# The key mask of two cross-attentions: from an addition on VectorE to a product of length one on TensorE

## The chip, the cores and the metric

The kernel runs on one core of one Trainium2 chip. The metric is the device time of one execution in microseconds (us), the median of several runs. Engine names are those of the profile: PE is the matrix engine TensorE, PEld its weight loads, DVE is VectorE, ACT is ScalarE, POOL is GpSimd, SP is SyncE.

## The reference, cut to what matters

Four layers run one after the other over `x` of shape (4, 512, 512): a gated memory layer, two equal cross-attention layers (L1 and L2, other weights), and a decoder layer. Of L1 and L2 this part matters:

```python
q = layernorm(x, ln_q_g, ln_q_b) @ Wq * 64 ** -0.5      # 16 heads of 64
k, v = split(media @ Wkv)                               # 64 keys in each batch
sim = einsum('bhid,bhjd->bhij', q, k)
sim = where(media_mask[:, None, None, :], sim, finfo.min)
attn = softmax(sim, axis=-1)
x = x + tanh(attn_gate) * (einsum('bhij,bhjd->bhid', attn, v) merged @ Wo)
```

The mask has one byte for each batch and key, (4, 64), and is the same for all heads and all queries. After the attention each layer has a feed-forward part of its own.

## The kernel before, in words

All engines run their own program; semaphores order them. The phases follow one another: K0 (keys and values of all layers), G (layer L0), A1 and F1 (attention and feed-forward of L1), A2 and F2 (of L2), Q3, A3, C3, Ml, Mv (layer L3). The change touches the phases A1 and A2.

Numbers in fp32 are split into a high and a low part (`_hi`, `_lo`), each of type fp32r, and `mm3` makes one product out of three matmuls (hi by hi, hi by lo, lo by hi; lines 422 to 424). ACT writes the high part (`hi_copy`), DVE the low part (`lo_of`). Products land in `ring`, four banks of PSUM of 512 columns used in turn, or in `y_psum`, which gathers the output of a layer.

A phase A takes four batches of 512 tokens (four tiles `t` of 128) one after the other, three in a loop and the last written out, and the 16 heads in two halves of 8. The order on PE in a batch (`body` in `block.tensor`) is: S0, the scores of the first half, four tiles of 12 short matmuls of 128 columns into one bank each; Q1, the queries of the second half, 48 matmuls of 512 columns; TO0, transposes of the probabilities and the product with the values; TR, transposes of the normalised next batch; S1, the scores of the second half; W0, the output product of the first half, 48 matmuls of 512 columns; Q2, the queries of the next batch; TO1; W1. The last batch has no TR and no Q2. `a_layout` numbers these groups, and `group` makes PE wait until the group three before has left its bank (`operand_ready`). `Q` with `scores_end` given waits in one go until all four score tiles have left the ring: `pe.wait_ge(scores_copied, scores_end)`.

On DVE, `S` does for each tile: an addition of the scores from the ring and the mask `kbias` into `sc` (line 1496, which counts `scores_copied`), the maximum of each head (line 1500), the subtraction of the maximum (line 1502, which counts `scores_shifted`); ACT then takes the exponential (line 1027); `finish` of the tile before takes sum, reciprocal and product (lines 1486, 1488, 1490). So PE's Q1 can begin when the fourth addition is done. `kbias` holds for each of 128 partitions a copy of the mask of all batches, 0 or the lowest fp32 number.

C3, a smaller cross-attention without a mask, has the same steps on DVE without an addition: maximum straight from the ring (line 1718), subtraction from the ring into `csc` (line 1720). A3 adds its causal mask in PSUM by a matmul with the identity (line 731) behind the score product (line 729).

Of the kernel before, what the change touches and what calls it, by code (L numbers as in the profile page):

```python
# [8 lines left out]
F32 = mybir.dt.float32  # L9
F32R = mybir.dt.float32r  # L10
# [18 lines left out]
HEADS3 = 16  # L29
HD3 = 32  # L30
H3 = HEADS3 * T
FLT_MAX = 3.4028234663852886e38
SLOTS = 34
SLOTS_A = 16
STAGES = 3
PARAMS = ["L1_xattn_ln_q_g", "L1_xattn_ln_q_b", "L1_xattn_ln_ff_g", "L1_xattn_ln_ff_b",
# [27 lines left out]
def build(nc, t_in, out, phases):  # L64
    with ExitStack() as ctx:
        def sb(name, shape, dt=F32, stack=ctx):
            return stack.enter_context(nc.sbuf_tensor(name, shape, dt))
# [10 lines left out]
        ident = sb("ident", [P, P])  # L78
        par = sb("par", [P, len(PARAMS), KT])
        gates = sb("gates", [P, len(GATES)])  # L80
        kbias = sb("kbias", [P, B, M])

        mask8 = xn[:, 3, 384:384 + B * M // 4].bitcast(I32)
        types = xn[:, 3, 448:448 + 2 * B * T].bitcast(I32)
# [137 lines left out]
            d_ += n_xn.get(ph, 0)  # L222
            e_ += 0 if ph in ("K0", "Q3") else B * T

        copied0 = {"A1": 0, "A2": 8 * B, "C3": 16 * B}


        def a_layout(last):
# [190 lines left out]
        def _(pe):  # L419
# [9 lines left out]
            def group(n, k, *needs):  # L429


                pe.wait_ge(operand_ready, n + max(k - 3, *needs, -3))
# [5 lines left out]
            def cut(parts, *index):  # L438
                return [p_[index] for p_ in parts]
# [122 lines left out]
            def phase_A(l):  # L562
# [3 lines left out]
                def Q(h, n, m, k0, scores_end=None):  # L566

                    if scores_end is not None:
                        pe.wait_ge(scores_copied, scores_end)
                    for p in range(4):  # L570
                        if scores_end is None:
                            group(n, k0 + p, k0)
                        wq = [part.rearrange("p (k c) -> p k c", k=KT) for part in weights((f"wq{l}", 4 * h + p))]
                        for k in range(KT):
                            last = mm3(ring[:, (m + k0 + p) % 4, :], cut(wq, slice(None), k),
                                       cut(xT, slice(None), k), k == 0, k == KT - 1)
                        last.then_inc(psum_full, 1)

                def S(h, n, m, k0, q_end):
                    for t in range(T):  # L580
                        group(n, k0 + t, q_end)
                        for p in range(4):
                            last = mm3(ring[:, (m + k0 + t) % 4, p * P:(p + 1) * P],
                                       cut(qT, slice(None), p, slice(t * P, (t + 1) * P)),
                                       cut(kbd, slice(None), slice((4 * h + p) * P, (4 * h + p + 1) * P)), True, True)
                        last.then_inc(psum_full, 1)

                def TO(h, n, m, k0, s_end):
# [21 lines left out]

                def body(b, n, m, last):
                    at, _ = a_layout(last)
                    u0 = copied0[ph] + b * 8
                    kv = ("12".index(l) * B + b + 1) * 32
                    pe.wait_ge(k_loaded, kv)
                    S(0, n, m, at["S0"], 0)
                    pe.wait_ge(v_loaded, kv)
                    Q(1, n, m, at["Q1"], u0 + 4)
                    TO(0, n, m, at["TO0"], at["S0"] + 4)
                    if not last:  # L620
                        TR(ph, n + at["TR"], m + at["TR"], xn0[ph] + b + 2)
                    S(1, n, m, at["S1"], at["Q1"] + 4)
                    pe.wait_ge(x_done, xd0[ph] + b * T)
                    W(0, n, at["TO0"])
                    if not last:
                        pe.wait_ge(operand_ready, n + at["TR"] + 4)
                        Q(0, n, m, at["Q2"], u0 + 8)
                    TO(1, n, m, at["TO1"], at["S1"] + 4)
                    W(1, n, at["TO1"])
# [607 lines left out]
        def _(dve):  # L1237
            steps = {"base": 0, "n": 0}

            def step(ins):  # L1240

                ins.then_inc(dve_step, 1)
                steps["n"] += 1

            def settle():
                dve.wait_ge(dve_step, steps["base"] + steps["n"])
# [226 lines left out]
            def phase_A(l):  # L1473
# [5 lines left out]
                    for p in range(4):  # L1479
                        lo_of(qT[1][:, p, :], ring[:, (m + p) % 4, :], qT[0][:, p, :], n + p, 0.125)  # L1480

                def S(b, n, m):
                    def finish(t):
                        dve.wait_ge(act_out, n + t + 1)
                        pv = pr[:, t, :].rearrange("p (h k) -> p h k", k=M)
                        step(nc.vector.tensor_reduce(sm[:, t, :], pv, AX, ALU.add))
                        settle()
                        step(nc.vector.reciprocal(sm[:, t, :], sm[:, t, :]))
                        settle()
                        nc.vector.tensor_tensor(pv, pv, sm[:, t, :].unsqueeze(2).to_broadcast([P, 8, M]),  # L1490
                                                ALU.mult).then_inc(operand_ready, 1)

                    for t in range(T):
                        sv = sc[:, t % 2, :].rearrange("p (h k) -> p h k", k=M)
                        dve.wait_ge(psum_full, n + t + 1)
                        nc.vector.tensor_tensor(sv, ring[:, (m + t) % 4, :].rearrange("p (h k) -> p h k", k=M),  # L1496
                                                kbias[:, bass.ds(b, 1), :].to_broadcast([P, 8, M]),
                                                ALU.add).then_inc(scores_copied, 1)
                        dve.wait_ge(scores_copied, body.scores + t + 1)
                        step(nc.vector.tensor_reduce(mx[:, t, :], sv, AX, ALU.max))  # L1500
                        settle()
                        nc.vector.tensor_tensor(sv, sv, mx[:, t, :].unsqueeze(2).to_broadcast([P, 8, M]),
                                                ALU.subtract).then_inc(scores_shifted, 1)
                        if t:
                            finish(t - 1)
                    finish(T - 1)
# [5 lines left out]

                def body(b, n, m, last, prefetch):
                    at, _ = a_layout(last)
                    body.scores = copied0[ph] + b * 8
                    S(b, n + at["S0"], m + at["S0"])
                    Q(n + at["Q1"], m + at["Q1"])
                    TO(n + at["TO0"], m + at["TO0"])
                    if not last:
                        split_T(n + at["TR"])  # L1520
                    body.scores = copied0[ph] + b * 8 + 4
                    S(b, n + at["S1"], m + at["S1"])
                    if not last:
                        Q(n + at["Q2"], m + at["Q2"])
                    TO(n + at["TO1"], m + at["TO1"])
                    if prefetch:
                        norm(b + 2)
                    residual(b, gate, y0[ph] + b * 8 + 8)
# [299 lines left out]
            dve.wait_ge(zeroed, 1)  # L1828
            dve.wait_ge(consts_loaded, CONSTS)

            step(nc.vector.tensor_copy(kbias[:].rearrange("p b m -> p (b m)"), mask8.bitcast(U8)))
            settle()
            step(nc.vector.tensor_scalar(kbias[:], kbias[:], -1.0, FLT_MAX, ALU.add, ALU.mult))
            settle()

            step(nc.vector.tensor_scalar(vis[:].rearrange("p a t -> p (a t)"), types, 1, None, ALU.is_equal))
# [131 lines left out]
```

## Time and profile before

| | |
|---|---|
| time, median of 3 runs | 3526.99 us (3523.54 to 3528.64) |
| the profiled execution | 3523.82 us |
| its span, first to last instruction | 3522.0 us |
| PE busy | 2791.5 us (79%) |
| DVE busy | 1744.2 us (50%) |
| ACT busy | 841.0 us (24%) |
| POOL busy | 644.9 us (18%) |
| mean granted TensorE clock | 0.888 |

The durations below belong to the profiled execution, whose time is 3.17 us below the median. The granted clock is the share of full speed that TensorE was given: 1.00 stands for 2.4 GHz and 0.50 for 1.2 GHz, its two levels; a value between them is a mean over a stretch.

### The profile page before, as it was taken

The numbers are of one execution on the slowest core, as the hardware profiler recorded it, in microseconds if no ns is written. First come the engines' busy times: TensorE is split into PE (matmuls) and PEld (weight loads), VectorE is DVE, ScalarE is ACT, GpSimd is POOL, SyncE is SP. The second block draws the span as 40 slices with busy tenths as digits, with TensorE's granted clock in tenths as the row PEclk, the third lists the DMA queues.
The fourth block names the chain that finished last, engine by engine and source line by source line (L and its number), as shares of the span: only waits on it lengthen the run. The fifth ranks groups of instructions, "written<-read, shape, count | busy, mean of one in ns | idle before, by whom it ended". The sixth has DMA issues, their size and how long they took to land.

```text
span 3522.0 us, 40289 instructions
## 1 busy us (share of the span) xinstructions
PE 2791.5 (79%) x13042; PEld 2284.0 (65%) x13043; DVE 1744.2 (50%) x3710; ACT 841.0 (24%) x1767; POOL 644.9 (18%) x720
## 2 busy tenths in 40 slices
PE   4267578886999968886999979788888556899977
PEld 3256457775777757765777757577777444688866
DVE  3434566654333266654333276586667676422221
ACT  2112122221111022221111011175556122111111
POOL 5300200006000300024000310353334100400340
PEclk8667678898999988898999989899999777899989
DMA  5420000003000100012000133442222200200111
GB/s 202 185 78 12 29 19 24 24 30 90 0 0 2 47 24 24 24 57 63 1 0 3 45 96 113 146 146 89 83 83 81 72 24 26 62 0 0 42 48 48
DMA packets 128290, 188.67 MB, mean 54 GB/s; under 512 B 11776, under 2 KB 61568, under 8 KB 128192
## 3 DMA queue, kind: packets, MB, share of 16 engines
q1 hardware_dynamic: 72320, 105.94, 9.7%
q10 hardware_dynamic: 55744, 81.35, 6.5%
q8 instruction: 54, 0.88, 0.1%
q14 instruction: 44, 0.36, 0.0%
q0 software_dynamic: 128, 0.13, 0.0%
HBM read 132.85 MB, written 54.53 MB: 53 GB/s over the span
## 4 chain that ended last, share of the span: by engine, by line
PE 53%; DVE 15%; issue 11%; POOL 6%; ACT 2%; ACTq 0%; DVEq 0%; POOLq 0%; DMA 0%
PE ring L422 11%; PE ring L424 10%; PE ring L423 10%; PE y_psum L422 7%; PE y_psum L423 6%; PE y_psum L424 6%; POOL p L412 5%; PE ring L444 2%; DVE bst L1285 1%; DVE pT_lo L1261 1%; DVE xT_hi L1324 1%; DVE nt L1274 1%; DVE xT_lo L1326 1%; DVE xn L1311 1%; DVE mx L1718 1%
## 5 line engine op out<-in xcount | busy, mean ns | idle before, releaser
L399 POOL TENSOR_SCALAR wa_hi<-stage 128x512 fp32r<-128x512 f32 x154 | 103.2, 670 | 2426.4 <-PE ring L424 1769.9
L422 PE MATMUL ring<-xT_hi,wa_hi 128*128 128x512 f32 x764 | 316.7, 415 | 121.1 <-DVE sc L1496 51.9
L424 PE MATMUL ring<-xT_hi,wa_lo 128*128 128x512 f32 x764 | 310.3, 406 | 0.0
L423 PE MATMUL ring<-xT_lo,wa_hi 128*128 128x512 f32 x764 | 310.2, 406 | 0.0
L1550 DVE CAST hT_hi<-hf 128x512 fp32r<-128x512 f32 x128 | 55.4, 433 | 508.8 <-PE y_psum L424 479.0
L444 PE MATMUL ring<-ident,xn 128*128 128x128 f32 x528 | 88.4, 329 | 236.2 <-DVE xn L1311 81.3
L422 PEld LDWEIGHTS ring<-xT_hi,wa_hi 128*128 128x128 f32 x764 | 152.0, 199 | 161.3 <-DVE sc L1496 52.8
L444 PEld LDWEIGHTS ring<-ident,xn 128*128 128x128 f32 x528 | 76.4, 171 | 250.0 <-DVE xn L1311 83.0
L412 POOL TENSOR_TENSOR p<-p,rec 128x128 f32<-128x128 f32 (+3 forms) x256 | 184.2, 722 | 238.0 <-DVE rec L1658 235.8
L1065 ACT ACTIVATE hf<-ring 128x512 f32<-128x512 f32 x128 | 76.6, 599 | 596.9 <-PE ring L424 542.2
L401 POOL TENSOR_TENSOR wa_lo<-stage,wa_hi 128x512 fp32r<-128x512 f32 x154 | 208.7, 1355 | 12.8
L424 PEld LDWEIGHTS ring<-xT_hi,wa_lo 128*128 128x128 f32 x764 | 151.3, 198 | 34.9
L423 PEld LDWEIGHTS ring<-xT_lo,wa_hi 128*128 128x128 f32 x764 | 152.4, 199 | 33.0
L1131 ACT ACTIVATE p<-ring,nm 128x128 f32<-128x128 f32 (+3 forms) x256 | 135.2, 528 | 112.2 <-DVE nm L1653 108.9
L1762 DVE TENSOR_TENSOR mf<-sg,ring 128x512 f32<-128x512 f32 x55 | 37.7, 686 | 214.9 <-PE ring L424 214.9
L1673 DVE TENSOR_TENSOR pT_lo<-y_psum,pT_hi 128x128 fp32r<-128x128 f32 (+3 forms) x256 | 123.4, 482 | 22.3 <-ACT pT_hi L1143 14.2
L741 PE MATMUL y_psum<-ident,p 128*128 128x128 f32 x640 | 120.5, 288 | 8.5 <-POOL p L412 6.7
L1263 DVE SCALAR_TENSOR_TENSOR qT_lo<-ring,qT_hi 128x512 fp32r<-128x512 f32 x64 | 44.3, 691 | 164.7 <-ACT qT_hi L909 164.7
L1653 DVE TENSOR_REDUCE nm<-ring 128x1 f32<-128x128 f32 (+3 forms) x256 | 122.6, 480 | 6.4 <-PE ring L731 5.0
L729 PE MATMUL ring<-k,q 128*128 128x128 f32 (+3 forms) x256 | 102.7, 406 | 23.6 <-DMA k<-scratch_k 20.5
L1143 ACT ACTIVATE pT_hi<-y_psum 128x128 fp32r<-128x128 f32 (+3 forms) x256 | 110.6, 432 | 28.6 <-PE y_psum L741 25.8
L759 PE MATMUL y_psum<-pT_hi,v_hi 128*128 128x512 f32 (+3 forms) x256 | 81.5, 359 | 42.4 <-DVE pT_lo L1673 42.4
(296 smaller groups left out, 7437.6 us busy)
## 6 DMA issues: line engine op xcount, KB each, us to landing
stage<-in_weights SPq DMA_DIRECT2D x228, 256.0 KB, 2.6
q<-scratch_q SPq DMA_DIRECT2D x128, 128.0 KB, 2.6
k<-scratch_k SPq DMA_DIRECT2D x128, 128.0 KB, 2.7
x<-in_x ACTq DMA_DIRECT2D x4, 1024.0 KB, 5.5
kv_k_hi<-bd_hi ACTq DMA_DIRECT2D x2, 2048.0 KB, 7.9
kv_k_lo<-bd_lo ACTq DMA_DIRECT2D x2, 2048.0 KB, 14.1
kv_v_hi<-bd_hi ACTq DMA_DIRECT2D x2, 2048.0 KB, 7.3
kv_v_lo<-bd_lo ACTq DMA_DIRECT2D x2, 2048.0 KB, 12.7
```

The source lines that it names most:

```text
L399: nc.gpsimd.tensor_scalar(hi, stage[:, n % STAGES, :], 1.0, 1.0, ALU.mult, ALU.mult).then_inc(w_hi, 1)
L401: nc.gpsimd.tensor_tensor(lo, stage[:, n % STAGES, :], hi.bitcast(F32), ALU.subtract).then_inc(w_ready, 1)
L412: nc.gpsimd.tensor_tensor(p3[:, s % 4, at], p3[:, s % 4, at], rec3[:, s:s + 1].to_broadcast([P, (s % T + 1) * P]), ALU.mult).then_inc(p3_r ...
L422: nc.tensor.matmul(o, l[0], r[0], start=first, stop=False)
L423: nc.tensor.matmul(o, l[0], r[1], start=False, stop=False)
L424: return nc.tensor.matmul(o, l[1], r[0], start=False, stop=last)
L444: last = nc.tensor.transpose(ring[:, (m0 + k) % 4, t * P:(t + 1) * P], src[:, t, k * P:(k + 1) * P], ident[:])
L741: last = nc.tensor.transpose(y_psum[:, s % 2, k * P:(k + 1) * P], p3[:, s % 4, k * P:(k + 1) * P], ident[:])
L1131: nc.scalar.activation(p3[:, s % 4, 0:n], ring[:, s % 4, 0:n], ACT.Exp, bias=nm3[:, s:s + 1], accum_out=sum3[:, s:s + 1]).then_inc(p3_exp, 1)
L1143: nc.scalar.activation(pT3[0][:, s // T % 2, 0:t + 1, t * P:(t + 1) * P], y_psum[:, s % 2, 0:(t + 1) * P].rearrange("p (k q) -> p k q", q= ...
L1653: nc.vector.tensor_reduce(nm3[:, s:s + 1], ring[:, s % 4, 0:(s % T + 1) * P], AX, ALU.max, negate=True).then_inc(sc3_max, 1)
L1673: nc.vector.tensor_tensor(lo, y_psum[:, s % 2, 0:(t + 1) * P].rearrange("p (k q) -> p k q", q=P), hi.bitcast(F32), ALU.subtract).then_inc( ...
```

## The change

The mask is no longer added on DVE. On PE each score tile begins with one matmul whose contraction has length one: the stationary operand is a single 1.0 (`ones_r`) repeated over 128 columns, the moving operand is one row of 64 mask numbers of the batch, repeated for the 8 heads to 512 columns. It opens the accumulation in the bank (start), and the 12 short matmuls of the tile add to it. DVE takes maximum and subtraction from the ring, as in C3. The wait of `Q` is now on `scores_shifted` (the fourth subtraction). `kbias` is one row instead of 128, of type fp32r, 0 or minus 2 to the 127th. A semaphore increment (`pe_passed`), which carries the wait, stands ahead of the mask matmul. Two slots of the weight buffer, which no phase used, go.

```diff
-FLT_MAX = 3.4028234663852886e38
-SLOTS = 34
+SLOTS = 32
-        kbias = sb("kbias", [P, B, M])
+        kbias = sb("kbias", [1, B, M], F32R)
+        ones_r = sb("ones_r", [1, 1], F32R)
...
                     if scores_end is not None:
-                        pe.wait_ge(scores_copied, scores_end)
+                        pe.wait_ge(scores_shifted, scores_end)
...
-                def S(h, n, m, k0, q_end):
+                def S(h, b, n, m, k0, q_end):
                     for t in range(T):
                         group(n, k0 + t, q_end)
+                        pe.sem_inc(pe_passed, 1)
+                        nc.tensor.matmul(ring[:, (m + k0 + t) % 4, :].rearrange("p (h k) -> p h k", k=M),
+                                         ones_r[:].to_broadcast([1, P]),
+                                         kbias[:, bass.ds(b, 1), :].to_broadcast([1, 8, M]), start=True, stop=False)
                         for p in range(4):
                             last = mm3(...
-                                       ..., True, True)
+                                       ..., False, p == 3)
...
                     for t in range(T):
-                        sv = sc[:, t % 2, :].rearrange("p (h k) -> p h k", k=M)
+                        scores = ring[:, (m + t) % 4, :].rearrange("p (h k) -> p h k", k=M)
                         dve.wait_ge(psum_full, n + t + 1)
-                        nc.vector.tensor_tensor(sv, ring[:, (m + t) % 4, :].rearrange("p (h k) -> p h k", k=M),
-                                                kbias[:, bass.ds(b, 1), :].to_broadcast([P, 8, M]),
-                                                ALU.add).then_inc(scores_copied, 1)
-                        dve.wait_ge(scores_copied, body.scores + t + 1)
-                        step(nc.vector.tensor_reduce(mx[:, t, :], sv, AX, ALU.max))
+                        step(nc.vector.tensor_reduce(mx[:, t, :], scores, AX, ALU.max))
                         settle()
-                        nc.vector.tensor_tensor(sv, sv, mx[:, t, :].unsqueeze(2).to_broadcast([P, 8, M]),
+                        nc.vector.tensor_tensor(sc[:, t % 2, :].rearrange("p (h k) -> p h k", k=M), scores,
+                                                mx[:, t, :].unsqueeze(2).to_broadcast([P, 8, M]),
                                                 ALU.subtract).then_inc(scores_shifted, 1)
...
-            step(nc.vector.tensor_copy(kbias[:].rearrange("p b m -> p (b m)"), mask8.bitcast(U8)))
-            settle()
-            step(nc.vector.tensor_scalar(kbias[:], kbias[:], -1.0, FLT_MAX, ALU.add, ALU.mult))
+            step(nc.vector.tensor_scalar(kbias[:].rearrange("p b m -> p (b m)"), mask8[0:1, :].bitcast(U8),
+                                         -1.0, 2.0 ** 127, ALU.add, ALU.mult))
+            step(nc.vector.memset(ones_r[:].bitcast(F32), 1.0))
             settle()
```

## Rows read from the trace of the kernel before

**Rows 1.** The page: busy time of the engines; the chain that ended last.
```profile
PE 2791.5 (79%) x13042; PEld 2284.0 (65%) x13043; DVE 1744.2 (50%) x3710; ACT 841.0 (24%) x1767; POOL 644.9 (18%) x720
...
PE 53%; DVE 15%; issue 11%; POOL 6%; ACT 2%; ACTq 0%; DVEq 0%; POOLq 0%; DMA 0%
```

**Rows 2.** PE's waits, A1 and A2 (F1 between): us, times, longest us.
```profile
PE ring L422 <- DVE sc L1496: 51.9, 6, 12.2
...
PE ring L422 <- issue: 14.8, 2, 7.4
```

**Rows 3.** Timeline of DVE, S0 of the second batch of A1: start, us.
```profile
567.31 0.68 DVE L1496 TENSOR_TENSOR sc<-ring,kbias 128x512 f32<-128x512 f32 x1
568.03 0.69 DVE L1500 TENSOR_REDUCE mx<-sc 128x8 f32<-128x512 f32 x1
...
576.57 0.68 DVE L1496 TENSOR_TENSOR sc<-ring,kbias 128x512 f32<-128x512 f32 x1
```

**Rows 4.** Timeline of PE, start of Q1 there; idle before, and releaser.
```profile
577.30 0.80 PE L422 MATMUL ring<-xT_hi,wa_hi 128*128 128x512 f32 x1 [7.49 <-DVE sc L1496]
```

**Rows 5.** Timeline of DVE in C3, scores of one batch.
```profile
2774.95 0.68 DVE L1718 TENSOR_REDUCE mx<-ring 128x8 f32<-128x512 f32 x1
2775.66 0.69 DVE L1720 TENSOR_TENSOR csc<-ring,mx 128x512 f32<-128x512 f32 x1
...
2782.75 0.69 DVE L1720 TENSOR_TENSOR csc<-ring,mx 128x512 f32<-128x512 f32 x1
```

**Rows 6.** Groups by form: busy us, mean ns, idle before.
```profile
L1500 DVE TENSOR_REDUCE mx<-sc 128x8 f32<-128x512 f32 x64 | 43.9, 686 | 2.2
...
L1718 DVE TENSOR_REDUCE mx<-ring 128x8 f32<-128x512 f32 x32 | 21.8, 681 | 0.0
```

**Rows 7.** Timeline of PE, first matmuls of W0 behind S1, first batch of A1.
```profile
521.03 0.73 PE L422 MATMUL y_psum<-wa_hi,oT_hi 128*128 128x512 f32 x1
521.57 0.63 PE L423 MATMUL y_psum<-wa_lo,oT_hi 128*128 128x512 f32 x1
```

**Rows 8.** The same, last batch of A1.
```profile
782.25 0.44 PE L422 MATMUL y_psum<-wa_hi,oT_hi 128*128 128x512 f32 x1
782.53 0.39 PE L423 MATMUL y_psum<-wa_lo,oT_hi 128*128 128x512 f32 x1
```

**Rows 9.** Timeline of PE in Q, first batch of A1, among 512-column matmuls.
```profile
455.35 0.63 PE L423 MATMUL ring<-xT_lo,wa_hi 128*128 128x512 f32 x1
455.78 0.63 PE L424 MATMUL ring<-xT_hi,wa_lo 128*128 128x512 f32 x1
```

**Rows 10.** Timeline of PE, end of W1, among 512-column matmuls, and first of S0.
```profile
564.11 0.39 PE L424 MATMUL y_psum<-wa_hi,oT_lo 128*128 128x512 f32 x1
564.34 0.22 PE L422 MATMUL ring<-kbd_hi,qT_hi 128*128 128x128 f32 x1
```

**Rows 11.** Timeline of PE in A3: score matmul, then its mask.
```profile
2563.59 0.48 PE L729 MATMUL ring<-k,q 128*128 128x512 f32 x1
2563.91 0.22 PE L731 MATMUL ring<-causal_r,ident_r 128*128 128x128 f32 x1
```

**Rows 12.** Groups by line: A3's score matmul, busy, mean ns, idle before.
```profile
L729 PE MATMUL ring<-k,q 128*128 128x128 f32 (+3 forms) x256 | 102.7, 406 | 23.6 <-DMA k<-scratch_k 20.5 <-DVE x L1686 3.1
```

**Rows 13.** Stretches from S1's first matmul to W0's end: length, busy (count) by engine, PEclk.
```profile
511.53:534.74 23.21, 23.21 (x97) 20.48 (x98) 16.91 (x30) 3.30 (x6) 0.00 (x0) 0.71 0.00 1
...
1304.76:1321.53 16.77, 16.77 (x97) 14.67 (x98) 16.14 (x29) 3.30 (x6) 0.00 (x0) 1.00 0.01 1
```

**Rows 14.** Stretch of Q1 behind the wait of rows 4, same columns.
```profile
577.30:589.90 12.60, 12.60 (x49) 10.26 (x49) 6.41 (x11) 2.43 (x4) 0.00 (x0) 0.86 0.00 0
```

**Rows 15.** Timeline of DVE, last step behind S1, first batch of A1.
```profile
528.40 0.69 DVE L1490 TENSOR_TENSOR pr<-pr,sm 128x512 f32<-128x512 f32 x1
```

**Rows 16.** Timeline of PE, start of Q2, first batch of A1.
```profile
534.58 0.40 PE L422 MATMUL ring<-xT_hi,wa_hi 128*128 128x512 f32 x1
```

**Rows 17.** Timeline of PE, start of S1, first batch of A1; idle before, and releaser.
```profile
511.53 0.33 PE L422 MATMUL ring<-kbd_hi,qT_hi 128*128 128x128 f32 x1 [2.06 <-DVE xT_lo L1326]
```

More of the change, by code:

```diff
@@ L223, in build @@
             e_ += 0 if ph in ("K0", "Q3") else B * T
-        copied0 = {"A1": 0, "A2": 8 * B, "C3": 16 * B}
+        copied0 = {"A1": 0, "A2": 8 * B, "C3": 0}
         def a_layout(last):
@@ L584, in S @@
                                        cut(qT, slice(None), p, slice(t * P, (t + 1) * P)),
-                                       cut(kbd, slice(None), slice((4 * h + p) * P, (4 * h + p + 1) * P)), True, True)
+                                       cut(kbd, slice(None), slice((4 * h + p) * P, (4 * h + p + 1) * P)), False, p == 3)
                         last.then_inc(psum_full, 1)
@@ L612, in body @@
                     at, _ = a_layout(last)
-                    u0 = copied0[ph] + b * 8
+                    u0 = s0[ph] + b * 8
                     kv = ("12".index(l) * B + b + 1) * 32
                     pe.wait_ge(k_loaded, kv)
-                    S(0, n, m, at["S0"], 0)
+                    S(0, b, n, m, at["S0"], 0)
                     pe.wait_ge(v_loaded, kv)
@@ L621, in body @@
                         TR(ph, n + at["TR"], m + at["TR"], xn0[ph] + b + 2)
-                    S(1, n, m, at["S1"], at["Q1"] + 4)
+                    S(1, b, n, m, at["S1"], at["Q1"] + 4)
                     pe.wait_ge(x_done, xd0[ph] + b * T)
@@ L1480, in Q, with S @@
                         lo_of(qT[1][:, p, :], ring[:, (m + p) % 4, :], qT[0][:, p, :], n + p, 0.125)
-                def S(b, n, m):
+                def S(n, m):
                     def finish(t):
@@ L1514, in body @@
                     at, _ = a_layout(last)
-                    body.scores = copied0[ph] + b * 8
-                    S(b, n + at["S0"], m + at["S0"])
+                    S(n + at["S0"], m + at["S0"])
                     Q(n + at["Q1"], m + at["Q1"])
@@ L1520, in body @@
                         split_T(n + at["TR"])
-                    body.scores = copied0[ph] + b * 8 + 4
-                    S(b, n + at["S1"], m + at["S1"])
+                    S(n + at["S1"], m + at["S1"])
                     if not last:
```

## Prediction

> **What bounds the kernel now.** I read the page first, for the balance. PE is busy 79% of the span, DVE 50%, and in the chain that ended last PE has the largest share, 53% [rows 1]. PE sets most of the time, but not every stage, so the second view is the list of what PE waits for, cut to the two changed phases. There the wait for the mask addition stands out: 51.9 us in six places, and two more of the same place that the view books under "issue", 14.8 us, because their release was not recorded [rows 2]. Together 66.7 us in eight places, one for each batch of A1 and A2. The third view, the timeline of DVE and PE around one of them, shows what is late: DVE starts on the four score tiles at 567.31, the fourth addition ends at 577.25 [rows 3], and PE begins Q1 at 577.30 after 7.49 us without work [rows 4]. DVE is bound by its own chain there; PE had all four tiles ready before.
>
> The second half of the heads is the reverse. S1 starts as soon as the transposed tiles are there [rows 17] and W0 follows. From S1's first matmul to W0's end PE is busy without a break, 23.21 of 23.21 us [rows 13]. DVE is done with the four tiles at 529.1 [rows 15], while PE comes to Q2, the first to ask for them, only at 534.58 [rows 16]. So the change takes work from the engine that is late in S0 and gives work to the engine that is late in S1. Both have to be counted.
>
> **The change part by part.**
>
> *The chain in S0.* Before: from the first addition to PE's restart 577.30 - 567.31 = 9.99 us [rows 3, 4]. After: for each tile a maximum from the ring, a subtraction from the ring, and the finish of the tile before. C3 does exactly this, so I read the new length there: from the first maximum, 2774.95, to the end of the fourth subtraction, 2782.75 + 0.69 = 2783.44, is 8.49 us [rows 5], and 0.05 us more until PE starts, as before. 8.54 instead of 9.99 saves 1.45 us. This is less than four additions at 0.72 us from start to start [rows 3], 2.88 us, because PE's wait moves from the first step of the fourth tile to its last: two steps of that tile are now ahead of PE. Queued behind this wait on PE are Q1 and all that follows, as before. The same number comes out of the steps: three additions of 0.72 less, and in the last tile 0.72 more. Eight batches: 8 x 1.45 = 11.6 us saved.
>
> Does a ring source slow the two steps? The maximum takes 686 ns from SBUF and 681 ns from the ring [rows 6], so no. The Trainium skill (VectorE: DVE Perf Modes, "The TRN2 errata") speaks against the change: its table gives a PSUM source 62 cycles more than an SBUF source, an estimate of 65 ns for each instruction. By it the saving would shrink to about 0.9 us a batch and the total to some 7 us; the row contradicts it here.
>
> *The mask matmuls in S0.* Four a batch, 32 in all. PE finishes its tiles before DVE asks for them and then idles 7.49 us [rows 4], so even 4 x 0.54 us (next part) fits. Nothing. In the first batch of each phase DVE comes to S0 still later, held by a normalisation, so the cover is larger there. If that cover were gone they would cost what they cost in S1.
>
> *The mask matmuls in S1.* Four a batch, 32 in all, in a stretch where PE has no gap, so their whole length counts. No row shows a contraction of length one. The nearest rows are 512-column matmuls. Behind short score matmuls, which is where the new one stands, one takes from its start to the next 521.57 - 521.03 = 0.54 us at half clock [rows 7] and 782.53 - 782.25 = 0.28 us at full clock [rows 8]. Among its like it takes 0.43 us at half [rows 9] and 0.23 us at full [rows 10]. A3's pair, a 512-column score matmul followed by a short mask, takes 0.32 us at full clock [rows 11]. I take 0.54 and 0.28, the rows with the same neighbour, and keep 0.43 and 0.23 as the lower bound, 0.54 and 0.32 as the upper. A price of nothing is a rival below.
>
> Which clock holds? Five of the eight stretches from S1 to W0's end look like the one of 23.21 us at a mean granted clock of 0.71, and three like the one of 16.77 us at 1.00 [rows 13]: one loop batch of A2 and the two last batches, which have no TR ahead. In the five S1 itself runs at half clock: what PE did before was TO0 and TR with their waits and 2.06 us of nothing [rows 17]. With the clocks as they are: 5 x 4 x 0.54 + 3 x 4 x 0.28 = 10.8 + 3.4 = 14.2 us added; bounds 11.4 and 14.6.
>
> The Trainium skill (TensorE: Matmul & The Clock Gate, "Back-to-back issue gap" and "Why this matters for your kernels") says that a matmul with a short contraction takes as long as a full one, and that the spacing is the columns over the clock: an estimate of 0.427 us at half and 0.216 us at full clock, which would make 11.1 us instead of 14.2 and the total a small gain. Rows 9 and 10 agree with it among equals, rows 7 and 8 are longer.
>
> *The semaphore increment ahead of each mask.* A3 has one ahead of each of its 256 score matmuls, and all their idle time, 23.6 us, is put down to a DMA and a DVE step, none to the issue of an instruction [rows 12]. I take nothing; the 0.32 us of the upper bound, 0.04 above my value, covers a visible rest.
>
> *Edits at nothing.* The later wait ahead of Q2: DVE's end lies 5.5 us before Q2 [rows 15, 16], and the mask matmuls move both. The shorter set-up runs once, before PE's first phase has its weights. The two dropped slots were in no phase's list. ACT's exponential for a tile still has the next tile's two steps on DVE as cover, as in C3. No DMA is moved past another queue.
>
> *The clock.* A stretch from S1 to W0's end costs 23.21 - 16.77 = 6.4 us more when the clock has fallen [rows 13]. The change shifts every start in these phases by a few us, and puts a full-width matmul at the head of S1. One stretch that goes from half to full gives back 6.4 us and 4 x 0.26 = 1.0 us of mask, 7.4 together; one that goes the other way costs as much. For S0, the idle time shrinks from 7.49 us by 1.45 us and by four masks of about 0.28 us, to about 4.9 us. That is still more than twice the 2.06 us behind which S1 starts at half clock, so I expect Q1 to start slow as now, at a mean of 0.86 [rows 14]. I count no net change of the clock.
>
> *Sum.* -11.6 + 14.2 = +2.6 us; with the bounds of the mask matmul -0.2 to +3.0. On the profiled execution's 3523.8 us this gives 3526.4, on the median, which lies 3.17 us higher, 3529.6 us. A measurement of this kernel can tell about 0.2%, 7.05 us, from no change. The forecast is no change that can be told.
>
> **The rivals.**
>
> *Two of the slow stretches keep the full clock* (faster). For it: one loop batch of three in A2 already does with the same order of work [rows 13], and the masks give PE more to do just where the clock is lost. Against it: five stretches of the six with a TR ahead are slow. Time: 2.6 - 2 x 7.4 = -12.2, 3514.8 us. With one stretch it is 3522.2, inside the 0.2%; it decides from the second on.
>
> *The other loop batch of A2 loses its clock too* (slower). One place: its stretch at 16.77 us becomes one of 23.21 with half-clock masks. For it: its five equals are slow. Against it: this is one of eight. Time: 2.6 + 7.4 = 10.0, 3537.0 us. It decides at once, since 7.05 is passed.
>
> *A length-one product costs PE almost nothing* (faster), because it loads one row. Then only the saving is left, -11.6, 3515.4 us. Against it: PE's time in the rows follows columns, 0.43 and 0.23 us, not rows.
>
> *The shorter idle time in S0 keeps the clock up* (faster). Q1 at a mean clock of 0.86 spends 28% of 12.60 us at half speed [rows 14] and loses half of that, 1.8 us; eight times 14 us. 3515 us. The Trainium skill (TensorE: Matmul & The Clock Gate, "Why this matters for your kernels") warns that idle gaps between bursts of matmuls bring the slow clock back; by it this rival fails, and the trace agrees, with a loss behind 2.06 us [rows 17].
>
> **How the numbers follow.** The sum without a net change of the clock 0.56; one slow stretch less 0.12 (both within 0.2%, less a little for the spread of the median); two or more less, or the clock kept in S0, 0.10; a free product 0.06; one stretch more at half clock, with what else could add to it, 0.16. Faster by over 0.2%: 0.10 + 0.06 + 0.01 = 0.17. Slower by over 0.2%: 0.16 and 0.06 of the first case, where the masks meet the upper bound and the clock moves a little, 0.22. Within: 0.61. The range of 3515 to 3540 us reaches from the free product and nearly the two stretches to a little above the slow rival. The likeliest case alone: 3524 to 3534.
>
> **What the profile of the changed kernel would show.** Right: in S0 from the first maximum to PE's Q1 8.5 us; PE's idle time there near 5 us; no addition on DVE, whose busy time falls by 64 x 0.68 = 44 us; 64 matmuls of length one, 32 of them in S1 at a spacing of 0.54 or 0.28 us; S1 at 1.1 us more at full and 2.2 us more at half clock. Wrong: a spacing near 0.1 us, a gap ahead of each mask, a step from the ring above 0.75 us, or S1 stretches that changed their clock in number. The last is the most likely cause of a miss.

## Result and the profile after

Before 3525.26 us (median of 4 runs, 3517.9 to 3528.64), after 3561.15 us (3553.42 to 3563.61, 4 runs): ratio 1.0101, 95% interval [1.0078, 1.0124]. The change makes the kernel about 1% slower. The forecast was 3529.6 us, no change that can be told; the measured time lies above the range of 3515 to 3540 us.

The page of the kernel after, the lines of [rows 1] (its profiled execution took 3559.39 us, its span is 3557.6 us):

```profile
PE 2869.5 (81%) x13106; PEld 2326.1 (65%) x13107; DVE 1700.2 (48%) x3646; ACT 839.4 (24%) x1767; POOL 642.8 (18%) x720
...
PE 55%; DVE 14%; issue 11%; POOL 5%; ACT 2%; ACTq 1%; DVEq 0%; DMA 0%; POOLq 0%
```

DVE lost 44 us of work and 64 instructions. PE gained 78 us for the 64 mask products, 1.2 us for each, where a product of 512 columns took 0.23 to 0.54 us in [rows 7] to [rows 10]: the first thing to look into. PE's waits in A1 and A2, as in [rows 2]:

```profile
PE ring L422 <- DVE sc L1502: 15.0, 6, 4.6
...
PE ring L422 <- issue: 3.1, 2, 1.6
```

The wait in S0 has fallen from 66.7 to 18.1 us. S0 itself shows why, on DVE and then on PE (second batch of A1, as in [rows 3] and [rows 4]):

```profile
566.39 0.68 DVE L1500 TENSOR_REDUCE mx<-ring 128x8 f32<-128x512 f32 x1
567.10 0.69 DVE L1502 TENSOR_TENSOR sc<-ring,mx 128x512 f32<-128x512 f32 x1
...
574.25 0.69 DVE L1502 TENSOR_TENSOR sc<-ring,mx 128x512 f32<-128x512 f32 x1
```
```profile
575.00 0.80 PE L422 MATMUL ring<-xT_hi,wa_hi 128*128 128x512 f32 x1 [1.51 <-DVE sc L1502]
```

From the first maximum to Q1 it is 8.61 us instead of 9.99. So the saving in S0 came. The loss is seen when each stage is taken from its first matmul to that of the next, over the eight batches (us, sums from the timeline of PE):

| | S0 | Q1 | S1 | W0 | sum |
|---|---|---|---|---|---|
| before | 113.2 | 105.4 | 65.1 | 98.7 | 382.3 |
| after | 100.8 | 102.3 | 102.9 | 102.9 | 408.8 |
| difference | -12.4 | -3.1 | +37.8 | +4.2 | +26.5 |

S1 alone lost three times what S0 gained. The stretches from S1 to W0's end, as in [rows 13] (first batch of A1; the loop batch of A2 that ran at full clock before; the last batch of A1), and below them the S1 part of the last one; the number behind the fifth engine is the granted clock:

```profile
507.27:533.63 26.36, 26.36 (x101) 21.74 (x101) 14.43 (x26) 3.20 (x6) 0.00 (x0) 0.68 0.00 1
1315.89:1342.39 26.50, 26.50 (x101) 21.86 (x102) 14.42 (x26) 3.19 (x6) 0.00 (x0) 0.68 0.00 1
779.08:802.57 23.49, 23.49 (x102) 19.34 (x102) 12.39 (x22) 3.12 (x5) 0.00 (x0) 0.78 0.00 1
...
779.08:789.36 10.28, 10.28 (x54) 8.85 (x53) 8.03 (x14) 2.49 (x4) 0.00 (x0) 0.71 0.00 0
```

The three stretches that held 1.00 before hold it no more, and those that were slow became longer too. Two causes, then: the price of the product, and the clock.

The price, at half clock (PE in S1, first batch of A1: end of one score tile, the mask product, start of the next tile):

```profile
510.37 0.41 PE L424 MATMUL ring<-kbd_hi,qT_lo 128*128 128x128 f32 x1
510.71 0.79 PE L583 MATMUL ring<-kbias,ones_r 1*128 x1
511.43 0.48 PE L422 MATMUL ring<-kbd_hi,qT_hi 128*128 128x128 f32 x1
511.71 0.41 PE L423 MATMUL ring<-kbd_lo,qT_hi 128*128 128x128 f32 x1
```

Score matmuls start 0.21 us apart. Around the product it is 0.34 us ahead of it, 0.72 behind it, 0.28 once more: a tile takes 3.47 us (514.18 - 510.71) instead of 10.30 / 4 = 2.57. At full clock (S1 of the last batch of A1):

```profile
780.78 0.28 PE L424 MATMUL ring<-kbd_hi,qT_lo 128*128 128x128 f32 x1
780.98 0.50 PE L583 MATMUL ring<-kbias,ones_r 1*128 1x512 f32 x1
781.41 0.33 PE L422 MATMUL ring<-kbd_hi,qT_hi 128*128 128x128 f32 x1
...
782.90 0.50 PE L583 MATMUL ring<-kbias,ones_r 1*128 1x512 f32 x1
783.32 0.41 PE L422 MATMUL ring<-kbd_hi,qT_hi 128*128 128x128 f32 x1
783.53 0.42 PE L423 MATMUL ring<-kbd_lo,qT_hi 128*128 128x128 f32 x1
```

Here it is 0.20 ahead and 0.43 behind; a tile takes 1.92 us (782.90 - 780.98) instead of 5.31 / 4 = 1.33. And behind the third product the score matmuls go from 0.11 to 0.21 us apart: the clock falls within S1, in a stage where PE never waits.

### The profile page after: what moved, and what is told of

It reads as the page before. It is cut to its first block, busy times and chain, and to the rows that moved or that the text cites. A ratio compares the mean times of both kernels' runs of the same rounds, so it can differ in the third digit from the quotient of the medians.

```text
span 3557.6 us, 40385 instructions
## 1 busy us (share of the span) xinstructions
PE 2869.5 (81%) x13106; PEld 2326.1 (65%) x13107; DVE 1700.2 (48%) x3646; ACT 839.4 (24%) x1767; POOL 642.8 (18%) x720
## 4 chain that ended last, share of the span: by engine, by line
PE 55%; DVE 14%; issue 11%; POOL 5%; ACT 2%; ACTq 1%; DVEq 0%; DMA 0%; POOLq 0%
PE ring L422 11%; PE ring L423 10%; PE ring L424 10%; PE y_psum L422 7%; PE y_psum L423 7%; PE y_psum L424 7%; POOL p L412 5%; PE ring L444 2%; DVE bst L1289 1%; DVE pT_lo L1265 1%; PE ring L583 1%; DVE xT_hi L1328 1%; DVE nt L1278 1%; DVE xT_lo L1330 1%; DVE xn L1315 1%
## 5 line engine op out<-in xcount | busy, mean ns | idle before, releaser
L401 POOL TENSOR_TENSOR wa_lo<-stage,wa_hi 128x512 fp32r<-128x512 f32 x154 | 207.8, 1349 | 12.8
L1761 DVE TENSOR_TENSOR mf<-sg,ring 128x512 f32<-128x512 f32 x55 | 37.8, 688 | 214.4 <-PE ring L424 214.4
L745 PE MATMUL y_psum<-ident,p 128*128 128x128 f32 x640 | 121.2, 289 | 12.9 <-POOL p L412 11.0
## 6 DMA issues: line engine op xcount, KB each, us to landing
kv_v_lo<-bd_lo ACTq DMA_DIRECT2D x2, 2048.0 KB, 12.8
```

The source lines that it names most:

```text
L401: nc.gpsimd.tensor_tensor(lo, stage[:, n % STAGES, :], hi.bitcast(F32), ALU.subtract).then_inc(w_ready, 1)
L745: last = nc.tensor.transpose(y_psum[:, s % 2, k * P:(k + 1) * P], p3[:, s % 4, k * P:(k + 1) * P], ident[:])
```

## The experiments

**Which part costs: the increment, the first half, the second half.** Theory: the products in S1 cost, the rest is free.

```diff
 # increment_only, on the kernel before
                         group(n, k0 + t, q_end)
+                        pe.sem_inc(pe_passed, 1)
 # first_half_len1 and second_half_len1, on the kernel after: H is 0 or 1
+                        if h == H:      # else: the addition on DVE, into sc
                             pe.sem_inc(pe_passed, 1)
                             nc.tensor.matmul(ring..., ones_r..., kbias[0:1, ...], start=True, stop=False)
```

> The kernel before with nothing but the semaphore increment ahead of each of its 64 score tiles; the mask is added on VectorE as before. Theory (shape): no change, within 0.1%. Rival (increment): the gap of 0.2 us at full and 0.34 us at half clock ahead of the first matmul of each tile appears here too, 32 of them uncovered in S1, 6 to 11 us or 0.2 to 0.3% slower, more if the clock follows.

Measured 1.0006 [0.9995, 1.0017]: the increment costs nothing that can be told. S1 of a last batch takes 5.31 us, as before; the first loop batch of A2 lost its full clock in this profile (S1 9.32 us instead of 5.41), which is taken up below.

> The product of length one only in S0, where PE idles; in S1 the mask is added on VectorE as before, with a step of its own, and the wait ahead of Q1 and Q2 is on the subtraction. Theory (shape): S0 to Q1 falls from 12.9 to 11.4 us in eight batches as in the changed kernel, S1 stays at its old lengths (5.3 at full, 9.3 to 10.3 us at half clock), so the time falls by about 12 us, 0.35% faster, about 3513 us. Rival (elsewhere): the 8 us by which the phases outside A1 and A2 are longer in the profile of the changed kernel belong to the change (the smaller weight buffer moves other tiles); then 8 us of the 12 are lost and the time is within 0.15%.

Measured 1.0017 [1.0007, 1.0026]. S0 fell to 100.6 us, as in the kernel after, but the time did not fall, against the theory's 0.35%. Where the saving went is taken up below.

> The product of length one only in S1, where PE is the bound; in S0 the mask is added on VectorE. Theory (shape): S1 takes 13.7 us in the six loop batches and 10.3 in the last ones as in the changed kernel, 38 us more in all, W0 behind it 4 us more, S0 saves nothing (it loses up to 1.4 us a batch, because Q1 now waits for the subtraction of a chain that still has the addition): 42 to 53 us slower, 1.2 to 1.5%. Rival (elsewhere): S1 is not what made the kernel slow, and the time is within 0.5%.

Measured 1.0188 [1.0175, 1.0201], worse than the whole change. S1 is 101.8 us, as after, so the loss is in S1. The surplus over the whole change is in S0, 124.8 us: PE's Q1 still waits for the subtraction, while the addition is back in the chain. The waits of PE in A1 and A2 show it beside the 51.9 us of before:

```profile
PE ring L422 <- DVE sc L1510: 58.1, 6, 11.2
...
PE ring L422 <- issue: 17.7, 2, 8.9
```

So the two halves of the edit (the product, and the wait moved to the later step) belong together: with the addition still in S0, the moved wait costs (124.8 - 113.2) / 8 = 1.45 us a batch, about what the whole edit gains there, (113.2 - 100.8) / 8 = 1.55 us.

**The number of rows.** Does the product cost what its 512 columns cost, or is it the one row? The same mask as a product of 128, 64 and 32 rows (both operands filled, each row with its share of the number):

```diff
-        kbias = sb("kbias", [1, B, M], F32R)
-        ones_r = sb("ones_r", [1, 1], F32R)
+        kbias = sb("kbias", [K, B, M], F32R)      # K = 128, 64, 32; the number is -2 ** 127 / K
+        ones_r = sb("ones_r", [K, 1], F32R)
```

> The mask product keeps its place in all 64 score tiles but contracts over 128 partitions instead of one: every partition holds the mask divided by 128, the stationary operand is 128 x 128 ones. Theory (shape): the product of length one is dear because it has another number of rows than the score matmuls around it, so PE empties itself ahead of it and behind it, and because the clock does not take it for work. Then with 128 rows the product costs 0.28 us at full and 0.54 us at half clock instead of the 0.57 and 0.91 us that one tile became longer, S0 holds the full clock to its end, and the time is about 3 us above the kernel before (within 0.3%). Rival (increment): the semaphore increment and the register address ahead of the product break the stream of matmuls; they are still there, so tiles stay at 1.91 and 3.47 us and the time stays 1.0% above the kernel before. Rival (any product): any 512-column product in S1 turns the clock down there; then tiles are short but S1 still runs at half clock in all loop batches and the time is 0.4 to 0.6% above.

> The kernel after with a mask product of 64 rows instead of one. With 128 rows S1 in the loop took 11.6 to 12.0 us and the last S1 6.2, with one row 13.7 and 10.3. Theory 'PE empties at every change of the number of rows': as with one row, 13.7 and about 10 us. Rival 'only a row group left empty costs': as with 128 rows, 12 and 6.2 us. In between, if the clock sees the filled rows: 13.7 in the loop, but under 8 us in the last batches, since the full clock holds there.

> As rows64, with 32 rows. Theory 'PE empties at every change of the number of rows': 13.7 us in the loop. Rival 'only a row group left empty costs': less than 13.7, and not more than rows64. If the clock sees the filled rows, the last S1 is longer than with 64 rows and not longer than the 10.3 us of one row.

rows128: 1.0061 [1.0048, 1.0074]; rows64 and rows32, one run each, 3545.53 and 3556.81 us. S1 of the last batch of A1, then S1 in the loop (first batch of A1 for 128 rows, second for the others); 128 rows:

```profile
777.80:784.04 6.24, 6.24 (x54) 6.06 (x52) 5.25 (x10) 1.86 (x3) 0.00 (x0) 1.00 0.00 0
...
509.90:521.88 11.98, 11.98 (x52) 11.59 (x53) 9.84 (x18) 2.57 (x5) 0.00 (x0) 0.50 0.01 1
```

64 rows:

```profile
782.04:789.57 7.53, 7.53 (x53) 6.36 (x53) 5.79 (x10) 1.86 (x3) 0.00 (x0) 1.00 0.00 0
602.17:615.90 13.73, 13.73 (x52) 11.63 (x53) 10.06 (x18) 2.56 (x4) 0.00 (x0) 0.50 0.00 0
```

32 rows:

```profile
779.60:789.88 10.28, 10.28 (x53) 8.86 (x53) 8.06 (x14) 2.49 (x4) 0.00 (x0) 0.71 0.00 0
599.75:613.48 13.73, 13.73 (x52) 11.63 (x53) 10.06 (x18) 2.57 (x5) 0.00 (x0) 0.50 0.00 0
```

These six lines separate the two causes.

Price: against S1 without a product (10.30 us at half clock, 5.31 at full), 128 rows cost (11.98 - 10.30) / 4 = 0.42 us a tile at half and (6.24 - 5.31) / 4 = 0.23 at full clock; 64 rows cost 0.86 and 0.56. One, 32 and 64 rows have the same price (13.73 us at half clock in all three; at full clock the products of neighbouring tiles start 1.91 us apart in all three), so it is not the number of rows that is paid for, but that it differs from that of the neighbours. Numbers between 64 and 128 were not run.

Clock: with 64 rows it stays at 1.00 through the last S1, with 32 rows and with one it falls (0.71) and S1 takes 2.75 us more at the same price. S0 shows the same: in the second batch of A1 the third tile takes 569.94 - 567.33 = 2.61 us in the kernel after, since the clock falls in it, and 572.23 - 570.32 = 1.91 us with 64 rows. The expectation of rows64 had this as its in-between case.

The time with 128 rows is another matter. The theory had 0.3%, and 0.6% was measured, as the rival of any product had it (0.4 to 0.6%); S1 does run at half clock in all six loop batches. But the one that ran at full clock before, in A2, falls with the increment alone too, so the product isn't shown to be the cause there, and the two last batches hold 1.00.

The weight loads show what is paid. One row (kernel after; weight loads only, same place as above), then 128 rows:

```profile
510.26 0.33 PEld L424 LDWEIGHTS ring<-kbd_hi,qT_lo 128*128 128x128 f32 x1
510.71 0.28 PEld L583 LDWEIGHTS ring<-kbias,ones_r 1*128 1x128 f32 x1
511.43 0.29 PEld L422 LDWEIGHTS ring<-kbd_hi,qT_hi 128*128 128x128 f32 x1 [0.44 <-issue]
```
```profile
603.67 0.33 PEld L424 LDWEIGHTS ring<-kbd_hi,qT_lo 128*128 128x128 f32 x1
603.88 0.33 PEld L583 LDWEIGHTS ring<-kbias,ones_r 128*128 128x128 f32 x1
604.09 0.33 PEld L422 LDWEIGHTS ring<-kbd_hi,qT_hi 128*128 128x128 f32 x1
```

Among equals the loads run ahead, one every 0.21 us, while earlier matmuls still stream. At a change of rows the load starts only with its own matmul (510.71 and 510.71, 511.43 and 511.43), and both start only as the matmul before ends (510.37 + 0.41 = 510.78, 510.71 + 0.79 = 511.50). This reads as PE emptying itself ahead of the product and again behind it; the profile has starts and durations, and does not show the array itself.

The Trainium skill (TensorE: Matmul & The Clock Gate, "Why this matters for your kernels") states that a single matmul with 32 rows takes the same time as one with 128. Between neighbours of 128 rows it does not hold here: 32 rows add 0.86 us to a tile at half clock and 128 rows 0.42, and the measurement decides.

**Is it the product or the change of shape?** Two products of half the number each, one behind the other; and, with the same four products a stage, two and two side by side:

```diff
 # length1_twice: the number is -2 ** 126
                         nc.tensor.matmul(ring..., ones_r..., kbias..., start=True, stop=False)
+                        nc.tensor.matmul(ring..., ones_r..., kbias..., start=False, stop=False)
 # length1_paired: tiles 1 and 3 as before the edit, tiles 0 and 2 with the product last
+                        if t % 2 == 1:
                             nc.tensor.matmul(ring..., ones_r..., kbias..., start=True, stop=False)
                         for p in range(4): ...
+                        if t % 2 == 0:
+                            nc.tensor.matmul(ring..., ones_r..., kbias..., start=False, stop=True)
```

> The kernel after with two products of length one at the head of each tile, one behind the other, each with half of the mask's number. Theory 'PE empties where the number of rows changes' (once ahead, once behind, between unlike shapes): the second product costs only its columns, 0.22 us at full and 0.43 us at half clock; S1 in the loop 4 x 0.43 = 1.7 us longer than after, 15.4 us, the last batches' S1 about 11.5 us, together some 13 us: 1.014 of before. Rival 'each product of length one empties PE by itself': the second costs as much as the first, 0.91 us at half clock, S1 in the loop 17.4 us, some 28 us more than after: 1.018.

> The kernel after, with the product of length one at the end of the first and third tile and at the head of the second and fourth, so that two of them follow each other: four changes of shape in a stage instead of eight, and the same number of products. Theory 'PE empties where the number of rows changes': S1 in the loop 13.7 - 2 x (0.91 - 0.43) = 12.8 us, the last ones about 9.6, some 7 us in all off the kernel after: 1.008 of before. Rival 'each product by itself': as after, 13.7 us, 1.010.

Twice: 1.0180 [1.0164, 1.0196]. That is the ratio of the rival, but S1 is that of the theory: 15.43 us in the loop (15.4 expected, 17.4 for the rival), over the eight batches 115.9 us, 13.0 more than after. PE around the pair:

```profile
608.74 0.41 PE L424 MATMUL ring<-kbd_hi,qT_lo 128*128 128x128 f32 x1
609.09 0.79 PE L583 MATMUL ring<-kbias,ones_r 1*128 x1
609.68 0.62 PE L586 MATMUL ring<-kbias,ones_r 1*128 x1
610.24 0.48 PE L422 MATMUL ring<-kbd_hi,qT_hi 128*128 128x128 f32 x1
```

From the last score of a tile to the first of the next 1.50 us, with a single product 511.43 - 510.37 = 1.06: the second adds 0.44, its columns. What both theories had left out is the cover in S0: with eight products PE is no longer ahead of DVE there (in the second batch of A1 DVE waits 0.67 us for the fourth tile), and S0 grows from 100.8 to 108.7 us; W0 takes another 3.6 us, since the clock comes back later.

Paired: 1.0078 [1.0059, 1.0097], as the theory had it (1.008). The interval ends just below the rival's 1.010, which is itself known only to within 1.0078 and 1.0124, so S1 has to decide: 12.98 and 12.77 us in the first two batches, 6.90 us in the last:

```profile
783.51:790.41 6.90, 6.90 (x53) 6.04 (x52) 5.58 (x10) 1.86 (x3) 0.00 (x0) 1.00 0.00 0
603.84:616.61 12.77, 12.77 (x52) 11.23 (x53) 10.12 (x18) 2.66 (x5) 0.00 (x0) 0.51 0.00 0
```

The loop has the 12.8 us of the theory, not the rival's 13.7. The last S1 is shorter than the 9.6 us expected, because here the clock holds; and Q1 takes 2.7 us more than in the kernel after (105.0 against 102.3), so that the time agrees with the theory in part by luck.

**Where the first half's saving goes.** first_half_len1 has S0's 12 us and little of S1's loss (71.7 us against 102.9), and yet is not faster. Theory: the tiles moved in memory slow later phases. Rival: the clock. The tiles' places alone, then the first half with the tiles where they were, with one row and with 128 (identity):

```diff
 # places_only, on the kernel before
-SLOTS = 34
+SLOTS = 32
+        ones_r = sb("ones_r", [1, 1], F32R)
 # first_half_old_places: SLOTS = 34, ones_r at the end of the list of A's tiles, on a slot not in use
 # first_half_identity: the same place
-                                         ones_r[:].to_broadcast([1, P]), kbias[0:1, ...]
+                                         ones_r[:] (identity, 128 x 128), kbias[:, ...]
```

> The kernel before, with the change's places in memory alone: two slots fewer in the weight buffer, and a tile of one number more, which moves all tiles behind it by a little. No instruction of the phases changes. Open from the first runs: the kernels built on the kernel after are 3 to 13 us longer outside the two changed phases than the kernel before with the increment alone. Theory 'places' (the moved tiles make later phases slower): 1.002 to 1.004, with the surplus in Q3, A3, Ml, Mv. Rival 'clock' (the surplus is stretches that fall to half clock or don't, by where the earlier phases end): 1.000 +- 0.001.

> The product of length one in the first half only (S0), the addition in the second half (S1), as in the run first_half_len1, but with the tiles where the kernel before has them (the number 1.0 sits in a weight slot that no phase uses). Theory 'places': the 12 us saved in S0 show in the time, 0.996 to 0.997, about 3512 us. Rival 'clock': about as first_half_len1 had it, 1.000 to 1.002, with S0 11.4 us a batch and the saving given back as half-clock stretches later.

> As first_half_old_places, but the mask product has 128 rows: identity as the stationary operand, the mask on all 128 partitions as the moving one. Theory 'one row empties PE': in S0 PE's four tiles get shorter and its clock stays full longer, but DVE sets the end of S0, so S0 stays 11.4 us a batch and the time is that of first_half_old_places within 0.1%. Rival 'the one row costs also in S0', since it brings the clock down for what follows: faster than first_half_old_places by 0.2% or more, Q1 below 12.5 us a batch.

> The kernel before once more, for a second profile. The kernels with the first half changed are 14 us shorter in A1 and A2 than the run with the increment alone, but only 2 to 3 us shorter in their medians. Theory 'the rest is the draw of the clock': in this second profile some phases that the change doesn't touch (F1 374.7 or 377.9 us, Q3 270 or 274 us, C3 185.6 or 187 us) differ by 1 to 4 us from the first profile of the same kernel. Rival 'the change makes them longer': they are as in the first profile within 0.5 us.

Measured: places_only 1.0017 [1.0008, 1.0026]; first_half_old_places 0.9994 [0.9984, 1.0004]; first_half_identity 0.9990 [0.9979, 1.0002]; before_again, the kernel before with no edit, 3523.61 us. So the moved tiles cost about 0.2%, 6 us, of which the profile does not say where it arises (the 14 us of surplus of that one execution lie ahead of A1, in A2 and behind it, and not in later phases alone, as the theory had it). But without them the 12 us still do not show, so the theory explains the smaller part only. Row number makes no difference in S0, as expected.

The rest can be read off by stages, first_half_old_places against before_again (spans 3521.6 and 3521.8 us): S0 100.6 against 113.3, Q1 103.5 against 105.5, S1 71.5 against 65.1, W0 100.4 against 98.6: -6.6 us in these stages, and +5.6 us behind A2. Of the 8.2 us that S1 and W0 lose, 6.4 are one stretch, the first loop batch of A2 (4.6 in S1, 1.8 in W0). Before (S1, W0), then with the first half changed:

```profile
1307.57:1312.98 5.41, 5.41 (x48) 5.41 (x49) 5.24 (x10) 0.96 (x3) 0.00 (x0) 1.00 0.01 3
1312.98:1324.20 11.22, 11.22 (x50) 9.10 (x50) 10.79 (x19) 2.33 (x4) 0.00 (x0) 1.00 0.00 1
```
```profile
1300.04:1310.08 10.04, 10.04 (x48) 10.04 (x49) 9.70 (x17) 2.02 (x4) 0.00 (x0) 0.52 0.00 0
1310.08:1323.08 13.00, 13.00 (x49) 10.43 (x50) 7.28 (x14) 1.26 (x2) 0.00 (x0) 0.85 0.00 1
```

No instruction of PE in S1 or W0 differs between the two. That stretch loses its clock in increment_only and places_only as well. It held the clock in both profiles of the kernel before and in none of the twelve of other kernels, whatever the edit.

The +5.6 us behind A2 is a balance. F2 is 3.6 us shorter (438.1 against 441.7 us from the end of A2's last product to the start of Q3's transposes), Q3 is 3.5 us longer, and A3, C3 and what follows are 5.7 us longer. Not all of it can be laid to the edit: A3 alone, from its first score to C3's first maximum, took 484.3 and 481.2 us in the two profiles of before, and against the first of them the balance is +2.7 us. Q3, which no kernel changes, is the term that comes back in every kernel with a product. Its transposes, then the first 26 us of its matmuls, then all of it up to A3's first score; before and first_half_old_places:

```profile
2044.97:2052.62 7.65, 5.49 (x32) 4.78 (x33) 5.54 (x8) 4.96 (x8) 0.00 (x0) 0.82 0.00 0
2052.62:2078.62 26.00, 26.00 (x119) 21.41 (x120) 14.95 (x28) 2.29 (x4) 0.00 (x0) 1.00 0.25 82
2044.97:2293.61 248.64, 206.08 (x977) 170.00 (x977) 147.58 (x310) 48.88 (x81) 30.78 (x32) 0.92 0.37 119
```
```profile
2035.55:2043.78 8.23, 6.36 (x32) 6.12 (x33) 5.82 (x8) 5.28 (x8) 0.00 (x0) 0.67 0.01 2
2043.78:2069.78 26.00, 26.00 (x111) 21.30 (x112) 13.60 (x26) 2.28 (x4) 0.00 (x0) 0.93 0.22 74
2035.55:2287.66 252.11, 208.87 (x976) 172.86 (x977) 148.49 (x310) 49.26 (x81) 30.76 (x32) 0.91 0.37 117
```

The full clock comes later, the 26 us hold 8 matmuls fewer, and the stage takes 3.5 us longer. It does not look like a draw between executions, as the expectation of before_again had it: this stretch takes 248.3 to 248.6 us in the three profiles of the kernel before and of the increment alone, 249.9 with the moved places, and 252.0 to 253.9 in all ten kernels with a product. (F1 does vary: from A1's last product to A2's first score it is 451.4 us in the first profile of before, 454.8 in the second and 454.5 after, so these 3.1 us are no effect of the change.) Why the clock comes later in Q3 stays open, and with it where all of the saving goes.

No version tried beats the kernel before by more than a measurement can tell.

## Why the prediction was wrong

**The chain in S0**: right. Forecast -11.6 us, measured -12.4; 8.61 us a batch against 8.54 forecast, with maximum and subtraction from the ring at 687 and 692 ns; the 65 ns more, an estimate from the table of the Trainium skill (VectorE: DVE Perf Modes, "The TRN2 errata"), do not show against the 686 and 704 ns from SBUF. The 44 us less on DVE came too.

**The products in S0 at nothing**: right in the time, but by less than thought. PE's idle time there is 1.51 us, not near 5, since the products cost twice as much and the clock falls among them. That is the time of the fourth tile's two steps on DVE: the cover is all but used up, and length1_twice shows it gone.

**The increment at nothing**: right (1.0006).

**The dropped slots at nothing**: not quite. They were in no phase's list, but the places alone cost about 0.2% (places_only 1.0017).

**The products in S1**: the first step that failed. The forecast was 14.2 us. With the clocks as they were, five stretches at 13.73 - 10.30 = 3.43 us and three at 7.53 - 5.31 = 2.22 make 23.8 us. The nearest rows [rows 7, 8] were those of 512-column matmuls with 128 rows, and for such a product the lower bound [rows 9, 10] would have been exact: rows128 measures 0.42 and 0.23. The 0.54 of [rows 7] is there too, but the next start makes up for it (rows128, PE in S1, second batch of A1):

```profile
603.99 0.73 PE L583 MATMUL ring<-kbias,ones_r 128*128 x1
604.52 0.31 PE L422 MATMUL ring<-kbd_hi,qT_hi 128*128 128x128 f32 x1
604.63 0.41 PE L423 MATMUL ring<-kbd_lo,qT_hi 128*128 128x128 f32 x1
604.84 0.41 PE L424 MATMUL ring<-kbd_hi,qT_lo 128*128 128x128 f32 x1
```

What no row of before showed, and the bounds therefore missed, is a product with fewer rows than its neighbours: it holds PE up twice, for 0.44 us more at half clock and 0.33 more at full. The rival of a nearly free product looked in the right place, the one row, with the wrong sign.

**No net change of the clock**: the second step that failed, 14.0 us against a forecast of nothing. They are the rest of S1's loss, 37.8 - 23.8 us, and all of it is clock: 13.72 - 5.41 - 2.22 = 6.1 in the loop batch of A2, 2 x 2.75 in the last batches, and 2.5 in the three loop batches whose S1 began fast (9.50, 9.30 and 9.63 us before). W0's +4.2 us are the same loss, carried on: 2.0 and 1.4 in the last batches and 1.6 in the loop batch of A2, less 0.8 in the other five. The prediction named changed clocks as the likeliest cause of a miss, and its rival on the slower side had the loop batch of A2 fall, for 7.4 us; that batch did fall, but it does so with the increment alone too, without a product. What the prediction did not have is that the product itself brings the clock down, so that the two last batches fall as well. Its rival on the faster side argued the other way, that the masks give PE more to do just where the clock is lost. rows64 holds the clock at the same spacing and rows32 does not, so the fall goes with the number of rows and not with the gaps alone; fewer gaps help too, since length1_paired with its one row holds it. The prediction also read [rows 17] as a start at half clock behind 2.06 us of nothing; in that batch S1's first matmuls are 0.11 us apart (511.92 - 511.81), as at full clock, and the clock falls about 0.9 us into the stage.

**Q1 behind the shorter idle time**: forecast slow as now, and it is: 0.85 to 0.88, 12.6 to 12.9 us. Five of the eight had been slower (13.4 to 13.8 us), hence -3.1 us, a small gain that was not in the sum. The path is only in part the one argued, the idle time: in the kernel after, the clock has fallen in S0's third tile, before PE idles at all. In rows64, where S0 keeps 1.00, Q1 still starts slow behind 3.73 us of idle time and takes 12.72 us.

**The sum.** -12.4 - 3.1 + 37.8 + 4.2 = 26.5 us in the stages. In the spans (3557.6 - 3522.0 = 35.6) the rest is 3.1 us around F1, which the second profile of before has too, 6.3 us behind A2, 1.5 us between the stages of A1 and A2, and -1.8 us ahead of A1. With a product of 128 rows, which is what the prediction priced, the stages give 389.8 - 382.3 = 7.5 us (10.0 for its slow rival), but the time still rises by 0.6%: the phases behind A2 lose 9.5 us, which the prediction had at nothing. What these phases take is not explained: 1921.4 and 1918.5 us in the two profiles of before, 1922.4 with 64 rows, 1927.7 after and 1930.9 with 128 rows.

## What to carry to other kernels

A matmul with few rows (1, 32 and 64 here) among neighbours of 128 is not cheap because its contraction is short: count its columns and two hold-ups of PE, 0.86 us in all at half clock and 0.56 at full, and put such matmuls side by side or fill their rows. Move work to the engine that sets the time only where that engine waits; in a stage without a gap every added microsecond counts, and the clock can fall on top. And before moving a step, look at which stretches hold the full clock: a saving upstream can be lost when one of them falls, as 6.4 us were here.

## What was not expected of the hardware

- Among matmuls of 128 rows, a 512-column one of 1, 32 or 64 rows costs the same, 0.86 us at half and 0.56 us at full clock a tile, and one of 128 rows 0.42 and 0.23; the weight loads stop running ahead at the change.
- PE busy without a gap can lose the full clock: with products of 1 or 32 rows in S1 it fell in the third of four tiles (granted 0.71), with 64 and 128 rows it did not (1.00).
- At half clock a 512-column matmul of 128 rows between short ones takes 0.53 us to the next start, and the one after that follows in 0.11 instead of 0.21 us (rows128): the first interval alone overstates the price.
